# The bias of the first attention's projection as a seventh product on TensorE, and its tile copied out by ScalarE

**Profiler page.** One profiled execution on the slowest core, in us unless ns is written; L12 is line 12 of the kernel. 1 busy time (PEld: TensorE's weight loads), 2 busy tenths in 40 slices (PEclk: granted clock), 3 DMA queues, 4 the chain that ended last, 5 costly groups with the idle time before them and its releaser, 6 DMA issues.

```text
span 1033.4 us, 18254 instructions
## 1 busy us (share of the span) xinstructions
PE 991.0 (96%) x6658; PEld 826.1 (80%) x6658; DVE 735.9 (71%) x2003; ACT 606.6 (59%) x1177; POOL 371.4 (36%) x646
## 2 busy tenths in 40 slices
PE   8999999989999898889999999999999999999997
PEld 6555655556658897778989999999999999999997
DVE  6676787767638779866557777766776876677764
ACT  5576657664359774455556666455666655466660
POOL 4455474562131574353722223322222232222600
PEclk9899999998999999999999999999999999999999
DMA  7100010012110001022201010010101011010101
GB/s 249 28 2 22 4 35 8 23 60 85 45 65 4 1 8 36 28 76 62 82 1 42 1 41 4 39 42 1 42 1 42 1 42 42 1 42 1 42 24 59
DMA packets 29234, 36.91 MB, mean 36 GB/s; under 512 B 1780, under 2 KB 26584, under 8 KB 29144
## 3 DMA queue, kind: packets, MB, share of 16 engines
q1 hardware_dynamic: 24728, 31.15, 9.5%
q10 hardware_dynamic: 4416, 4.59, 1.4%
HBM read 31.40 MB, written 4.20 MB: 34 GB/s over the span
## 4 chain that ended last, share of the span: by engine, by line
PE 56%; DVE 4%; POOL 2%; issue 1%; ACT 1%; DVEq 0%; POOLq 0%; ACTq 0%
PE ps L1947 25%; PE ps L1964 24%; PE ps L1837 2%; PE ps L1919 2%; DVE ln_stats L2366 1%; PE ps L1977 1%; PE ps L1888 1%; POOL hs L1734 1%; POOL x_b L1734 0%; PE ps L1851 0%; DVE amp L2402 0%; PE ps L1866 0%; PE ps L1879 0%; PE ps L1788 0%; DVE att L2458 0%
## 5 line engine op out<-in xcount | busy, mean ns | idle before, releaser
L2202 ACT ACTIVATE G<-ps,bias_col 128x512 f32<-128x512 f32 x192 | 135.9, 708 | 176.6 <-PE ps L1947 167.9
L1964 PE MATMUL ps<-w_h,G_h 128*128 128x256 f32 x736 | 204.3, 278 | 0.0
L1964 PE MATMUL ps<-w_l,G_h 128*128 128x256 f32 x736 | 204.0, 277 | 0.0
L1964 PE MATMUL ps<-w_h,G_l 128*128 128x256 f32 x736 | 204.0, 277 | 0.0
L2506 DVE TENSOR_TENSOR G_l<-G,G_h 128x512 fp32r<-128x512 f32 x192 | 155.8, 820 | 59.6 <-ACT G_h L2203 59.6
L1764 POOL TENSOR_TENSOR x_a<-xn,mlp_g 128x1024 f32<-128x1024 f32 x20 | 68.0, 3399 | 333.8 <-DVE xn L2534 333.8
L708 ACT ACTIVATE probs<-ps 128x512 f32<-128x512 f32 (+3 forms) x256 | 98.3, 441 | 96.5 <-PE ps L847 95.7
L1947 PE MATMUL ps<-xT_h,w_h 128*128 128x512 f32 x384 | 151.7, 395 | 0.2 <-issue 0.2
L1947 PE MATMUL ps<-xT_h,w_l 128*128 128x512 f32 x384 | 149.9, 390 | 0.0
L1947 PE MATMUL ps<-xT_l,w_h 128*128 128x512 f32 x384 | 149.5, 389 | 0.0
L1124 DVE CUSTOM_DVE_ANT_0 ps<-ps,q_mask 128x128 f32<-128x128 f32 (+3 forms) x256 | 120.8, 512 | 29.5 <-PE ps L836 29.0
(11 more groups left out here) (330 smaller groups left out, 2099.8 us busy)
## 6 DMA issues: line engine op xcount, KB each, us to landing
w_raw<-L_ffn_W_T SPq DMA_DIRECT2D x12, 1024.0 KB, 5.1
hs<-L_attn_hidden_states SPq DMA_DIRECT2D x8, 512.0 KB, 3.9
x_kept<-hs SPq DMA_DIRECT2D x4, 512.0 KB, 4.1
w_raw<-x_kept SPq DMA_DIRECT2D x2, 1024.0 KB, 5.3
out<-xn SPq DMA_DIRECT2D x3, 512.0 KB, 2.8
w_raw<-L_ffn_ent_w_T SPq DMA_DIRECT2D x1, 1024.0 KB, 9.8
w_raw<-L_ffn_ent_pw SPq DMA_DIRECT2D x1, 1024.0 KB, 12.0
heads_T<-neg_rows SPq DMA_DIRECT2D x64, 2.0 KB
```

Of the source, the lines that this page charges most:

```text
L1964: mm = pe.matmul(ps[:, 4 + t // 2, (t % 2) * D:(t % 2 + 1) * D], x[b % 2][f][:, t * P:(t + 1) * P], w2_chunk(w, f), start=(k == 0), stop=( ...
L2202: act.activation(G32[n % 4], bank, ACT.Gelu, bias=bias)
```

**Timings so far.**

| what | value |
|---|---|
| time, median of 3 runs (lowest to highest) | 1035.62 us (1034.5 to 1036.26) |
| span of the profiled execution | 1033.4 us |
| busy share over the span | PE 96%, DVE 71%, ACT 59%, POOL 36% |
| window 48 to 120 us: busy of 72 us | PE 67.15, DVE 52.14, ACT 46.66, POOL 33.42 |
| window 120 to 195 us: busy of 75 us | PE 70.82, DVE 60.09, ACT 50.15, POOL 41.17 |
| granted clock in windows 24 to 28, 28 to 32, 32 to 36, 36 to 44 us | 1.00, 0.87, 0.50, 0.89 |
| L1173, bias added by VectorE in the entries | 24 times, mean 557 ns |
| L789, ScalarE's copy of the output weights | once, 0.63 us for 128x512 |
| L708, ScalarE's exponential of 128x384 | mean 490 ns |

**Computes.**

```python
qkv = jnp.einsum('bsh,hf->bsf', hidden_states, w_qkv) + b_qkv     # 256 -> 768 columns
qkv = qkv.reshape(B, S, NUM_HEADS, 3 * HEAD_DIM)
# q, k, v of each head; rotary on 4 columns of q and k
scores = jnp.einsum('bhqd,bhkd->bhqk', q, k)
scores = jnp.where(causal, scores, -jnp.inf)
probs = jax.nn.softmax(scores, axis=-1)
attn = jnp.einsum('bhqk,bhkd->bhqd', probs, v)
y = jnp.einsum('bsh,hf->bsf', attn.transpose(...).reshape(B, S, H), w_out) + b_out
x = layernorm(x + y)
# then: x = layernorm(x + gated mixing FFN(x)); x = layernorm(x + linear attention(x));
#       x = layernorm(x + six GELU MLP blocks(x))
```

**Change tried.** In the entries each projection becomes seven matmuls. The seventh multiplies 64 rows, of which two (64 and 96) are ones and the others zeros, with rows 64 to 127 of a bias tile that hold the high half of the bias in rows 64 to 95 and the low half in rows 96 to 127. ScalarE then copies the bank to `qkv`, and VectorE takes no part. The prologue's eight tiles keep their addition on VectorE; after it, ScalarE rounds the bias to a spare tile, and VectorE makes the two halves. ScalarE's new copy stands ahead of the copy of the output weights and of the last copies of turned heads (`first_copies(RT - 1)`).

```diff
--- before.py
+++ after.py
@@ -395,7 +395,7 @@
     OFF = [sum(COLS[:i]) for i in range(RT)]
     s = g.first = sems(top, nc, "ident_in rope_in const_in first_T first_p first_v first_s first_copied qkv_in0 qkv_in1 out_in wsplit_h wsplit_l g_wout const_v mask_v x_in xres_in g_res g_ones "
              "p_work work_read p_ex ex_read a_xT a_attT a_nT v_xT g_rope g_chain g_val a_stack stack_low "
-             "p_max v_max v_neg m_row0 m_row1 p_score a_exp g_sel p_out a_out v_chain v_norm g_x1 "
+             "g_one a_bias v_bias_low p_max v_max v_neg m_row0 m_row1 p_score a_exp g_sel p_out a_out v_chain v_norm g_x1 "
              "phase_in v_turn a_sin v_mod mod_out mod_in small_in wave_rows_in path_in gate_in ent_in l1_in last_in "
              "v_bias v_matrix a_split v_split a_gate_h v_gate_l p_gate a_gate p_tail v_tail a_c")
     wqkv_h = put(nc, "wqkv_h", g.early, 0, [KC, 3 * D], F32R)
@@ -419,6 +419,9 @@
     rope = put(nc, "rope", g.rope_place, 0, [2, RT, 4])
     b_qkv = put(nc, "b_qkv", g.small, 1552, [3 * D])
     b_out = put(nc, "b_out", g.small, 2320, [D])
+    b_rows = put(nc, "b_rows", g.small, 1552, [3 * D], F32R)
+    b_spare = put(nc, "b_spare", g.small, 3760, [3 * D], F32R)
+    one_rows = put(nc, "one_rows", g.small, 3504, [P], F32R)
     turned = put(nc, "turned", g.small, 2576, [2, 2 * UH * 4])
     wave_phase = put(nc, "wave_phase", g.small, 2704, [4, 4 * D // P])
     bias_rows = put(nc, "bias_rows", g.small, 2736, [P], F32, BIAS_COLS)
@@ -552,6 +555,11 @@
 
     @block.gpsimd
     def _(pool):
+        pool.memset(one_rows[SLOT:P, :].bitcast(F32), 0.0).then_inc(s["g_one"], 1)
+        pool.wait_ge(s["g_one"], 1)
+        for row in (SLOT, SLOT + 32):
+            pool.memset(one_rows[row:row + 1, :].bitcast(F32), 1.0).then_inc(s["g_one"], 1)
+            pool.wait_ge(s["g_one"], 2 + (row > SLOT))
         pool.memset(val[:, :, :, DH:2 * DH], 1.0).then_inc(s["g_ones"], 1)
         pool.wait_ge(s["rope_in"], 32)
         chain = Chain(pool, s["g_chain"])
@@ -701,6 +709,14 @@
             act.activation(heads_T[:, u, 0, :, t * P:(t + 1) * P],
                            exchange.rearrange("p (b c) -> p b c", c=P), ACT.Copy).then_inc(s["ex_read"], 1)
 
+        def copy_heads(i, when, half, t):
+
+            n = tile_number(i, half, t)
+            act.wait_ge(s["p_work"], WORK.number(i, when, ("project", (half, t))))
+            wait(act, s["stack_low"], n - RT + 1)
+            wait(act, s["g_val"], n - RT + 1)
+            act.activation(qkv[:, t, :], work[:, 0:UC], ACT.Copy).then_inc(s["work_read"], 1)
+
         def exponentials(i, p, r):
             j = J_ORDER[r]
             for o in range(2):
@@ -757,6 +773,8 @@
                         copy_q(i, when, *arg)
                     elif kind in ("x_T", "att_T", "next_T"):
                         high(i, when, kind, arg)
+                    elif kind == "project":
+                        copy_heads(i, when, *arg)
                     if (p, r) in HIGH_AT and of_entry(when, HIGH_AT[p, r][0]):
                         stack_high(i, *HIGH_AT[p, r])
                     if when == "last" and (p, r) == (2, 3):
@@ -785,6 +803,8 @@
             stack_high(-1, 2, t, stacks[t % 2])
             if t:
                 first_copies(t - 1)
+        act.wait_ge(s["first_v"], 2 * RT)
+        act.activation(b_spare[SLOT:P, :], b_qkv[SLOT:P, :], ACT.Copy).then_inc(s["a_bias"], 1)
         act.wait_ge(s["out_in"], 16)
         act.activation(wout_h[:, :, :], raw_out, ACT.Copy).then_inc(s["wsplit_h"], 1)
         first_copies(RT - 1)
@@ -876,12 +896,12 @@
                 mm = pe.transpose(exchange[:, t * P:(t + 1) * P], out_T[:, t * P:(t + 1) * P], ident[:, :])
             mm.then_inc(s["p_ex"], 1)
 
-        def project(bank, half, t):
+        def project(bank, half, t, stop=True):
             u, n = half % 2, 0
             for c in range(KC):
                 for x, w in ((x_h, wqkv_h), (x_h, wqkv_l), (x_l, wqkv_h)):
                     mm = pe.matmul(bank[:, 0:UC], x[:, c, t * P:(t + 1) * P],
-                                   w[:, c, u * UC:(u + 1) * UC], start=(n == 0), stop=(n == 5))
+                                   w[:, c, u * UC:(u + 1) * UC], start=(n == 0), stop=(stop and n == 5))
                     n += 1
             return mm
 
@@ -909,7 +929,13 @@
                 keep_busy(exchange, 3)
             wait(pe, s["work_read"], WORK.number(i, when, (kind, arg)))
             if kind == "project":
-                mm = project(work, *arg)
+                if (i, when) == (0, "first") and arg == (2, 0):
+                    pe.wait_ge(s["g_one"], 3)
+                    pe.wait_ge(s["v_bias_low"], 1)
+                project(work, *arg, stop=False)
+                u = arg[0] % 2
+                mm = pe.matmul(work[:, 0:UC], one_rows[SLOT:P, :], b_rows[SLOT:P, u * UC:(u + 1) * UC],
+                               start=False, stop=True)
             elif kind == "stack":
                 pe.wait_ge(s["stack_low"], tile_number(i, *arg) + 1)
                 mm = turn_stack(work, k_stack)
@@ -1164,15 +1190,7 @@
 
         def take_work(i, when, kind, arg):
             v.wait_ge(s["p_work"], WORK.number(i, when, (kind, arg)))
-            if kind == "project":
-                half, t = arg
-                u, n = half % 2, tile_number(i, half, t)
-
-                wait(v, s["stack_low"], n - RT + 1)
-                wait(v, s["g_val"], n - RT + 1)
-                v.tensor_tensor(qkv[:, t, :], work[:, 0:UC], b_qkv[:, u * UC:(u + 1) * UC], ALU.add
-                                ).then_inc(s["work_read"], 1)
-            elif kind == "bias":
+            if kind == "bias":
                 v.tensor_copy(g.bias_col[:, :], work[:, 0:BIAS_COLS]).then_inc(s["work_read"], 1)
                 v.sem_inc(s["v_bias"], 1)
             elif kind == "entangle":
@@ -1294,7 +1312,7 @@
                 kind, arg = table.get((p, r), (None, None))
                 if when == "last" and (p, r) in PREPARE_AT:
                     next(work_ahead)
-                if kind in ("project", "out", "bias", "entangle", "constant", "offset"):
+                if kind in ("out", "bias", "entangle", "constant", "offset"):
                     take_work(i, when, kind, arg)
                 if group_at(p, r, when):
                     take_outputs(i, when, p // 2 - 1)
@@ -1381,6 +1399,9 @@
             if t == 0:
                 take_rows(-1, "before", 0, 0, 0)
         negate(0, 1)
+        v.wait_ge(s["a_bias"], 1)
+        v.tensor_tensor(b_rows[SLOT + 32:P, :], b_qkv[SLOT + 32:P, :], b_spare[SLOT + 32:P, :].bitcast(F32), ALU.subtract)
+        v.tensor_copy(b_rows[SLOT:SLOT + 32, :], b_spare[SLOT:SLOT + 32, :].bitcast(F32)).then_inc(s["v_bias_low"], 1)
         entries(v, entry)
         take_outputs(B - 1, "after", GROUPS - 1)
         for c in range(KC):
```

**After the run.** The kernel now needs 1.0% more time.

The changed kernel takes 1045.82 us (median of 4 runs, 1044.04 to 1047.26), against 1035.06 us for the kernel before on the same chip. The ratio is 1.010, with a 95% interval of 1.0087 to 1.0114: slower by 10.8 us between the medians. The profiled span is 1042.8 us, 9.4 us more than the 1033.4 before.

What follows compares the result with a forecast made beforehand. The prediction took TensorE, 93 to 94% busy in the first attention, as the bound; 4.3 + 2 - 7 + 3.5 + 0.8 = +3.6 us gave 1039.0 us, range 1033.5 to 1044.0.

Steps and rivals of the forecast that it cites:

- VectorE's relief: First attention: VectorE loses 24 additions, 13.4 us; shorter TensorE waits for the maxima and emptied projection bank return about 7 us.
- ScalarE's late copies in the prologue: Prologue: ScalarE waits for the last first addition, its copies end at 26.9 us, the maxima's matmul starts 3.5 us later.
- VectorE's two operations before the first entry: Prologue: two new VectorE operations on 768 columns, about 1.7 us before the first entry, cost perhaps 0.8 us.
- The seventh product: First attention: 24 more TensorE products of 384 columns at 0.18 us each, 4.3 us, nearly all on the path.
- ScalarE's copy ahead of the exponentials: First attention: copies of about 0.5 us delay the next exponentials; TensorE's 13.8 us wait for their banks grows about 2 us.
- the row that the prediction used: First attention: TensorE's 3.3 us wait for the emptied projection bank, most of which was expected to come back.

**Why the prediction was wrong: the right side, too small, for VectorE's relief returned almost nothing.**

The main cause of the loss is two costs that delay TensorE in full and that next to nothing pays back. The sizes by the trace come from the starts of the attention's first score matmul in each round, set against the same starts in the kernel before: the lag is how much later one of them is, and the growth is what the lag gains over the rounds of the first three entries (the sequences) that run at full clock in both traces. One is a late start, 4.4 us of lag at the second pair of heads: ScalarE's preparation of the bias stood ahead of copies that the first entry needed. The other is the seventh product in 24 projections, a growth of 4.5 us, after the 0.7 us that ScalarE's emptying of the bank gives back. With both undone and ScalarE still emptying the bank, the kernel took 1034.24 us against 1035.6 for the kernel before (ratio 0.9987, interval 0.9978 to 0.9997); with both in place it took 1045.82 against 1035.06. By the times, preparing the bias late was worth 4.7 us with the seventh product in (ratio 1.010 to 1.0055) and 5.9 us with it left out (1.0044 to 0.9987); leaving the product out was worth 5.8 us with the early preparation and 7.0 us with the late one. Each of these four has an uncertainty of about 2 us, since each ratio is known to some 0.0010 to 0.0015, so they agree with the trace and do not size the two costs more closely.

- **The side: right, the size: not.** The forecast was slower, 1039.0 us with a range of 1033.5 to 1044.0. The measured time lies above the range. The forecast rise was 3.6 us, the measured one 10.8.

- **ScalarE's late copies in the prologue: the mechanism right, the size in part by luck.** The prediction read the end of the last addition, set the durations of the queue behind it on top, and expected the matmul for the maxima at about 27.0 us and 3.5 us of delay (the durations add up to 26.8 us, not to the 26.9 that it gives). The matmul began at 26.29 us, 2.78 us later than before, in an execution whose last addition ended 0.4 us earlier. The first scores came 3.44 us late; the other 0.66 us arose at a lower granted clock (0.87 and 0.70 from 24 to 28 and from 28 to 32 us, against 1.00 and 0.87), which the forecast did not have. With that one copy moved behind the others the ratio fell from 1.010 to 1.0059, about 4.2 us.

- **VectorE's two operations before the first entry: about right.** 0.8 us was expected; they take 0.95 and 0.55 us, and moving them took the lag at the second pair of heads from 0.57 to -0.03 us, 0.6 us, or 0.85 us counted from the first scores.

- **The seventh product: sized somewhat too small, incomplete in mechanism.** 24 times 0.18 us, 4.3 us, was expected as TensorE's own time. Without the product the growth went from +4.5 to -0.7 us, so it costs 5.2 us, 0.22 a tile, and that kernel's ratio was 1.0044. It is not an issue slot alone. Behind 128-row products the product of 64 rows begins 0.27 us after the one before, not 0.17 or 0.18, beside the first score matmul on the other 64 rows. That step is not new: in the kernel before, the scores followed the sixth product at the same 0.27 us. What is new is that it stands on the way to the emptied bank: over the tiles at full clock ScalarE begins to empty the bank 0.744 us after the sixth product, and 0.376 us without the seventh: 0.37 later. Made over 128 rows the seventh product begins 0.17 us after the sixth, the emptying begins 0.17 us later, and the growth is 2.7 us instead of 4.5 (the times, ratios 1.0087 and 1.010, do not separate the two). The Trainium skill, "TensorEngine Tiling (Array Packing)", Key Properties, says that changing the tiling mode drains TensorE. The trace fits that: the step is 0.27 us where the products go from 128 to 64 rows, in both kernels, against 0.17 where they stay at 128. By the same section of the Trainium skill, different tiles can execute matmuls in parallel. The trace agrees: all 24 seventh products have a score matmul on the other half that starts within 0.01 us of them, as at 118.17 us.

- **ScalarE's copy ahead of the exponentials, expected to cost 2 us: wrong.** TensorE's wait for the exponentials, 13.8 us before, was 14.4 after. ScalarE stood idle 35.6 us in total ahead of the 24 copies, waiting for the seventh product: the scores that it works on next are issued with or behind it. In total its waits for TensorE hardly changed, 72.8 us before and 71.8 after. The copy stands at the end of such a wait, and it is shorter than VectorE's addition, 0.49 us against 0.56.

- **The relief of VectorE, expected to give back about 7 us: the step that failed.** The prediction took the rows in which TensorE waits for the maxima and for the emptied bank and let most of them vanish with the 13.4 us of additions. Neither wait went away. TensorE's waits for the maxima fell from 11.2 us (7.7 on loads, 3.5 on matmuls) to 10.5. Its weight loads waited 5.9 us for the emptied bank while VectorE emptied it (3.3 of them in the row that the prediction used) and 7.7 us with ScalarE; without the seventh product it was 5.0. VectorE's waits for TensorE, 22.7 us ahead of the maxima and 14.0 ahead of the additions, together 36.7, became 51.7 us ahead of the maxima: 15.0 more, so the freed 13.4 us became idle time (the stretch compared, which ends with the attention, is 10 us longer after the change). Where it was measured alone, with the seventh product left out, the move of the emptying to ScalarE gave 0.7 us; with the seventh product in, emptying by VectorE instead made the growth 6.4 us rather than 4.5, so it gave 1.9 us, most of it the shorter copy. Neither is near 7, nor near the 5 that the prediction had left after its 2 us for ScalarE. The rows of waits said how long TensorE waited for VectorE, not that the additions were what VectorE was late for; with the additions gone nearly all of that wait was still there.

- **The sum as it was.** The prediction had 4.3 + 2 - 7 + 3.5 + 0.8 = 3.6 us. By the trace it is 5.2 for the product, -0.7 for ScalarE's copies and 4.4 for the prologue, together 8.9, and the profiled span was 9.4 us longer. The other 0.5 are 0.3 of half-clock stretches that fall elsewhere and a few tenths at full clock in the last entry: between the same rounds of both traces, those at half clock in the changed kernel alone cost +1.7 us (granted clock 0.72 from 60 to 66 us) and +1.4 us (0.79 from 144 to 152), one that only the kernel before had, 0.79 from 200 to 208 us, gives 1.3 back, and those in the last entry give 1.5 back on balance. The medians differ by 10.8 us, 1.4 more than the profiled spans. The profiled execution of the changed kernel took 1044.6 us; two of its four executions had a lower granted clock over the whole span, 0.985 and 0.986 against 0.989 and 0.988, and took 1047.1 and 1047.3 us. What lowered it there no trace shows. The prediction did not price the clock behind the gap in the prologue. The granted clock was 0.87 in the changed kernel's window 24 to 28 us, in which TensorE was busy 1.72 of 4 us; in the run without the seventh product it was 0.54, 0.50 and 0.50 in the three windows behind that gap, and the lag at the second pair of heads was 5.91 us instead of 4.37.

**What to carry to other kernels.**

Before counting a relieved engine's time as a gain, ask what the bounding engine waits for in those very rounds, and check whether the relieved engine's next input comes from the bounding engine: if so, the relief turns into its idle time. A preparation that is needed much later goes behind every operation that the next stage needs, since what stands behind it waits as well: here ScalarE waited 4.35 us for its input, with the copies that the first entry needed behind it, and one copy of 0.84 us with that wait cost about 4 us. An extra product in a chain that ends in one shared bank is not priced by its issue distance alone: ask also how much later the bank is emptied, and how often its next user waits for that. Here one more product of 384 columns took a slot of 0.17 us, the emptying came 0.37 us later, and the cost was 0.22 us a tile. By the traces a product of few rows was dearer there than one of all rows. Whether it costs less as the first product of its group was not run.

**What the runs showed of the hardware.**

A 64-row product right behind 128-row products began 0.27 us after the last one (128-row ones follow at 0.17 to 0.18), and ran beside a score matmul of the other 64 rows with the same start (118.17 us). The first product behind such a change of rows is listed with 0.44 us, whichever way the change goes (the seventh product and the first scores at 118.17 us; in the kernel before, a first 128-row product of a projection at 130.93 us); those of 384 columns that follow with the same rows are listed with 0.34, of 64 rows too (118.45 us). Emptying a bank of 128x384 took ScalarE 0.49 us and VectorE 0.56 us, and VectorE needed the same 0.56 us for the plain copy as for the addition with the bias.
